# Decay attention: decay on the diagonal blocks by a table, off the diagonal by factors on the read and write lines

**Trace summary.** The page is one execution under the profiler, slowest core; times in us unless marked ns, Lnnn a source line. Parts: engine busy times, 40 slices in busy tenths (PEclk is TensorE's granted clock), DMA queues, the critical chain, the costliest instruction groups (busy, mean ns, idle before and its releaser), DMA issues. The chain is left out here.

```text
span 5848.3 us, 94053 instructions
## 1 busy us (share of the span) xinstructions
PE 4866.3 (83%) x29708; PEld 2466.9 (42%) x29708; DVE 3629.9 (62%) x7306; ACT 3322.5 (57%) x5310; POOL 1362.7 (23%) x1404
## 2 busy tenths in 40 slices
PE   6999768569988957857888758799999999999677
PEld 2222258524444427842222236344344344344355
DVE  5444454477777775347777762476777777776661
ACT  5999644425555553427888622565655665655422
POOL 1111045424434405532333126100000000000046
PEclk8999879779999978979999967899999999999777
DMA  3222121213333312132232223200000000000222
GB/s 82 65 65 62 43 56 39 66 56 90 90 91 93 90 45 58 39 86 54 50 66 52 69 55 50 52 1 0 0 0 0 0 0 0 0 0 0 69 40 43
DMA packets 227983, 265.40 MB, mean 45 GB/s; under 512 B 36842, under 2 KB 194378, under 8 KB 221320
## 3 DMA queue, kind: packets, MB, share of 16 engines
q1 hardware_dynamic: 184276, 194.85, 12.6%
q0 software_dynamic: 43392, 66.57, 6.3%
HBM read 163.86 MB, written 96.65 MB: 45 GB/s over the span
## 5 line engine op out<-in xcount | busy, mean ns | idle before, releaser
L3938 ACT ACTIVATE prob_wide<-slot_wide 128x1024 f32<-128x1024 f32 x512 | 497.3, 1026 | 182.6 <-PE slot_wide L3826 182.5
L2166 ACT ACTIVATE prob_decay<-slot_decay 128x640 f32<-128x640 f32 x512 | 358.8, 705 | 343.2 <-PE slot_decay L2013 341.9
L990 ACT ACTIVATE prob_rms<-slot_rms 128x1024 f32<-128x1024 f32 x512 | 504.1, 1092 | 54.6 <-PE slot_rms L833 52.3
L2500 DVE TENSOR_TENSOR slot_decay<-slot_decay,dtab_decay 128x512 f32<-128x512 f32 (+3 forms) x1024 | 453.9, 493 | 129.6 <-PE slot_decay L1992 109.6
L990 ACT ACTIVATE prob_relative<-slot_relative 128x1024 f32<-128x1024 f32 x512 | 497.8, 1048 | 48.5 <-PE slot_relative L833 47.0
L3826 PE MATMUL slot_wide<-qT_wide,kT_wide 64*128 64x512 f32 x2048 | 510.5, 617 | 8.0 <-ACT prob_wide L3938 8.0
L3274 POOL DMA_INDIRECT xg_choice_b<-xn_rows_choice_b,ids_choice_b x64 | 61.1, 954 | 1924.2 <-DVE ids_choice_b L3540 1905.3
L3840 PE MATMUL obank_wide<-prob_wide,v_wide 128*64 128x512 f32 x2048 | 467.7, 598 | 15.3 <-issue 11.6
L1355 DVE TENSOR_TENSOR prob_relative<-prob_relative,rtab_relative 128x1024 f32<-128x1024 f32 (+1 forms) x256 | 395.2, 1549 | 132.2 <-ACT prob_relative L990 124.0
L3914 ACT ACTIVATE rinv_wide<-rbank_wide 128x512 f32<-128x512 f32 x128 | 76.4, 597 | 481.0 <-PE rbank_wide L3851 481.0
L4008 DVE TENSOR_TENSOR sums_wide<-sums_wide,prob_wide 128x1024 f32<-128x1024 f32 x256 | 312.7, 1221 | 15.1
(11 more groups left out here) (858 smaller groups left out, 10378.7 us busy)
## 6 DMA issues: line engine op xcount, KB each, us to landing
scratch_decay<-parts_decay SPq DMA_DIRECT2D x192, 128.0 KB, 2.4
qst_decay<-scratch_decay SPq DMA_DIRECT2D x128, 128.0 KB
scratch_rms<-parts_rms SPq DMA_DIRECT2D x96, 128.0 KB, 2.4
kst_rms<-scratch_rms POOLq DMA_DIRECT2D x96, 128.0 KB, 5.4
kst_decay<-scratch_decay SPq DMA_DIRECT2D x192, 64.0 KB
kin_decay<-scratch_decay SPq DMA_DIRECT2D x192, 64.0 KB
scratch_relative<-parts_relative SPq DMA_DIRECT2D x96, 128.0 KB, 2.4
kst_relative<-scratch_relative POOLq DMA_DIRECT2D x96, 128.0 KB, 6.2
```

The lines of the kernel that those rows point to most:

```text
L990: nc.scalar.activation(prob[:, Q % 2, p:G:2, at:at + m], slot[:, u % 3].rearrange("p (k c) -> p k c", k=2)[:, :, 0:m], ACT.Exp).then_inc(e ...
L2166: nc.scalar.activation(prob[:, Q % 2, j, 0:c1 - c0], slot[:, u % 3, c0:c1], ACT.Exp).then_inc(exp_done, 1)
L2500: last = nc.vector.tensor_tensor(sl, sl, dtab[:, h, 0:m], ALU.mult)
L3938: nc.scalar.activation(prob[:, Q % 2, u % 4, :], slot[:, u % 2, :], ACT.Exp).then_inc(exp_done, 1)
```

**Old kernel.**

| | before |
|---|---|
| time, median of 3 runs | 5854.44 us (5849.51 to 5864.74) |
| the profiled execution | 5850.39 us, span 5848.3 us |
| loop of the decay stage | about 1254 to 2095 us of the span, 16 batches |
| DMA in that loop | 87 to 96 GB/s, 30 to 34% of the engines |
| write of one 128 KB part to DRAM, issue to landing | 2.4 us |
| DMA issues for one batch | 12 writes, 44 stacks |

**Task.**

```python
def _L0_attn_b_ref(x, w_qkv, b_qkv, w1_write, w2_write, w1_read, w2_read, w_out, b_out, decay_logits, bias_scale):
    ...                                            # B, T, D = 16, 512, 128; H = 16 heads, dh = 8
    std_logits = jnp.einsum('bhqd,bhkd->bhqk', q, k) * scale
    write_lines = exterior(w1, w2)                 # 6 numbers for each token and head
    read_lines = exterior(r1, r2)
    J_write = jnp.einsum('bthi,ij->bthj', write_lines, _J6)
    incidence = jnp.einsum('bqhp,bkhp->bhqk', read_lines, J_write)
    decays = jax.nn.sigmoid(decay_logits)          # one for each head
    diffs = pos[:, None] - pos[None, :]
    past = diffs > 0
    weights = decays[:, None, None] ** diffs_pos[None] * past[None].astype(x.dtype)
    bias = incidence * weights[None] * bias_scale[None, :, None, None]
    logits = std_logits + bias
    logits = jnp.where(causal_mask[None, None], -jnp.inf, logits)
    attn = jax.nn.softmax(logits, axis=-1)
    out = jnp.einsum('bhqk,bhkd->bqhd', attn, v).reshape(B, T, D)
    return out @ w_out.T + b_out
```

**Patch.** Off the diagonal the decay from key k to query q is the product of a factor on the query (a power of the distance from the end of the key's block) and one on the key (within its block). VectorE now multiplies the transposed read and write lines by these factors (768 columns of queries, one stretch for each key block that has queries after it, and 512 columns of keys), and VectorE and ScalarE split the faded lines into three bf16 parts too (steps FADE and FADE_MID, at units 20 to 23). The faded products lie in rows of their own of the same key stack, so one key stack serves scores, plain lines and faded lines, and three query stacks (qst, qin, qfar) with zeros elsewhere choose among them. Lines take 6 rows for a head in place of 8. Stacks are moved for eight heads at a time, and the product with the table is left for the two diagonal blocks of a unit. The size sums on GpSimd move from unit 17 to 11. There are 21 writes and 26 stacks for a batch.

```diff
-        WRITTEN = 16 * 3
+        STACKED = 16 * 13
+        WRITTEN = (16 * 3, 16 * 4)
+        HALF = H // 2
+        LC = 6
+        LR = H * LC
         SR = NP * DH
-        KR = 2 * SR if decay else SR + 12 if relative else SR
+        FR = SR + NP * LC
+        KR = FR + NP * LC
         KS = KR + 3
+        QF = (0, 3 * P, 5 * P)
+        QV, KV = 6 * P, 3 * P
...
-            "decay": dict(line=(3, 4), qkv=(6, 7, 8, 9), cross=5, norms=9, root=(13, 15), lnexp=14, ext=16, size=17,
-                          turn=(12, 14, 19, 21), mid=1, o3=10, z=16, y=23, peak=22, bound=24, o=(18, 25, 30), lag=2,
+            "decay": dict(line=(3, 4), qkv=(6, 7, 8, 9), cross=5, norms=9, root=(13, 15), lnexp=14, ext=16, size=11,
+                          turn=(12, 14, 19, 21), mid=1, o3=10, z=16, y=23, peak=22, bound=24, fade=(20, 22), o=(18, 25, 30), lag=2,
                           lead=0),
...
             # SyncE
+                def write(i):
+                    d = DH if i < 2 else LC
+                    for j, dst in key_planes(scr[i], d) if i % 2 else query_planes(scr[i], d):
+                        sp.dma_start(dst, part(i, j)).then_inc(scr_written[i], 16)
+                def write_far(i):
+                    for j, dst in key_planes(far_scr[1], LC) if i else query_planes(far_scr[0], LC):
+                        sp.dma_start(dst, far_part(i, j)).then_inc(far_written[i], 16)
+                def stack_queries(g, st, r0, area, d, m):
+                    heads = slice(HALF * g, HALF * g + HALF)
+                    src = area[0:2 * d, heads, :].unsqueeze(1).to_broadcast([2 * d, 2, HALF, m])
+                    sp.dma_start(st[r0:r0 + 4 * d, heads, :], src).then_inc(stacked[g], 16)
+                    src = area.rearrange("(j d) h t -> j d h t", j=3)[0:3:2, :, heads, :]
+                    sp.dma_start(st[r0 + 4 * d:r0 + 6 * d, heads, :], src).then_inc(stacked[g], 16)
+                def stack_keys(g, r0, area, d):
+                    heads = slice(HALF * g, HALF * g + HALF)
+                    src = area[0:2 * d, heads, :].unsqueeze(0).to_broadcast([2, 2 * d, HALF, S])
+                    sp.dma_start(kst[r0:r0 + 4 * d, heads, :], src).then_inc(stacked[g], 16)
+                    sp.dma_start(kst[r0 + 4 * d:r0 + 6 * d, heads, :], area[2 * d:4 * d, heads, :]
+                                 ).then_inc(stacked[g], 16)
...
                     if step == "STACK":
-                        for l in range(NL):
-                            for i in (2 * l, 2 * l + 1):
-                                sp.wait_ge(parts_ready, at["parts", i])
...
-                            for g in range(2 if l < NL - 1 else NG):
-                                for k in range(0 if g >= 2 else l, l + 1):
-                                    for side in range(2):
-                                        if g == 0:
-                                            sp.wait_ge(scr_written[2 * k + side], at["written"])
-                                        if k == 0 and side == 0 and not at_start(b, -1):
-                                            sp.wait_ge(s_filled, at["used", g])
-                                        stack(g, k, side)
+                        for i in range(2):
+                            sp.wait_ge(parts_ready, at["parts", i])
+                            if i == 0 and not at_start(b, -1):
+                                for g in range(2):
+                                    sp.wait_ge(stacked[g], at["read"])
+                            write(i)
+                        for i in range(2):
+                            sp.wait_ge(scr_written[i], at["written", i])
+                        if not at_start(b, -1):
+                            sp.wait_ge(s_filled, at["used", 0])
+                        stack_scores(0)
+                        for i in (2, 3):
+                            sp.wait_ge(parts_ready, at["parts", i])
+                            write(i)
+                        sp.wait_ge(faded_split, at["faded", 0])
+                        write_far(0)
...
+                        for i in range(2):
+                            sp.wait_ge(scr_written[2 + i], at["written", i])
+                        stack_lines(0)
+                        sp.wait_ge(faded_split, at["faded", 1])
+                        write_far(1)
+                        for i in range(2):
+                            sp.wait_ge(far_written[i], at["written", i])
+                        stack_far(0)
+                        if not at_start(b, -1):
+                            sp.wait_ge(s_filled, at["used", 1])
+                        stack_scores(1)
+                        stack_lines(1)
+                        stack_far(1)
...
             # TensorE, step I
                         if kp == 0 and j == 0:
-                            pe.wait_ge(stacked[g], (b + 1) * STACKED)
+                            pe.wait_ge(stacked[g // 2], (b + 1) * STACKED)
                         slot_free(pe, b, u)
                         for kb in blocks(kp):
                             q0, at, m = span(kb)
+                            if m > P:
+                                nc.tensor.matmul(
+                                    slot[:, u % 3, at + P:at + m], kst[:, h, kb * P:(kb + 1) * P],
+                                    qfar[:, h, QF[kb]:QF[kb] + m - P], start=True, stop=False, skip_group_check=True)
                             last = nc.tensor.matmul(
-                                slot[:, u % 3, at:at + m], kin[:, h, kb * P:(kb + 1) * P],
-                                qst[:, h, q0:S], start=True, stop=False, skip_group_check=True)
+                                slot[:, u % 3, at:at + P], kst[:, h, kb * P:(kb + 1) * P],
+                                qin[:, h, q0:q0 + P], start=m == P, stop=False, skip_group_check=True)
                         last.then_inc(i_filled, 1)
...
             # ScalarE
+                    if step == "FADE":
+                        i = a[0]
+                        act.wait_ge(turn_drained, n * PARTS + (3 + i))
+                        if not at_start(b, -1):
+                            act.wait_ge(far_written[i], n * WRITTEN[i])
+                        nc.scalar.copy(far_part(i, 0), far_value(i)).then_inc(faded_high, 1)
+                    if step == "FADE_MID":
+                        i = a[0]
+                        act.wait_ge(faded_rest, n * 2 + (i + 1))
+                        nc.scalar.copy(far_part(i, 1), far_value(i)).then_inc(faded_mid, 1)
...
             # VectorE
+                        if i == 2:
+                            dve.wait_ge(sums_ready, n + 1)
+                            for kb in range(3):
+                                m = KV - kb * P
+                                nc.vector.tensor_tensor(far_value(0)[:, QF[kb]:QF[kb] + m],
+                                                        turned(b, i)[:, (kb + 1) * P:S], qfade[0:LR, 0:m], ALU.mult)
+                        if i == 3:
+                            nc.vector.tensor_tensor(
+                                far_value(1).rearrange("p (b k) -> p b k", k=P),
+                                turned(b, i).rearrange("p (b k) -> p b k", k=P),
+                                kfade[0:LR].unsqueeze(1).to_broadcast([LR, TPB, P]), ALU.mult)
...
+                    if step == "FADE":
+                        i = a[0]
+                        dve.wait_ge(faded_high, n * 2 + (i + 1))
+                        nc.vector.tensor_tensor(far_value(i), far_value(i), far_part(i, 0), ALU.subtract
+                                                ).then_inc(faded_rest, 1)
+                    if step == "FADE_MID":
+                        i = a[0]
+                        dve.wait_ge(faded_mid, n * 2 + (i + 1))
+                        nc.vector.tensor_tensor(far_part(i, 2), far_value(i), far_part(i, 1), ALU.subtract
+                                                ).then_inc(faded_split, 1)
+                        dve.wait_ge(faded_split, n * 2 + (i + 1))
...
                     if step == "I":
                         u = a[0]
                         h, g, kp, j = unit(u)
                         dve.wait_ge(i_filled, b * UNITS + (u + 1))
-                        for kb in blocks(kp):
-                            q0, at, m = span(kb)
-                            sl = slot[:, u % 3, at:at + m]
-                            last = nc.vector.tensor_tensor(sl, sl, dtab[:, h, 0:m], ALU.mult)
-                        last.then_inc(biased, 1)
+                        q0, at, m = span(blocks(kp)[0])
+                        step = S - at
+                        own = slot[:, u % 3, at:at + 2 * step].rearrange("p (a c) -> p a c", a=2)[:, :, 0:P]
+                        nc.vector.tensor_tensor(own, own, dtab[:, h, :].unsqueeze(1).to_broadcast([P, 2, P]), ALU.mult
+                                                ).then_inc(biased, 1)
```

(160 more changed lines are left out.)

445 lines of the change are left out of this document (125 added, 320 removed).

**Effect.** Change in run time: +6.4%.

The changed kernel took 6231.55 us (median of 8 runs, 6221.69 to 6242.93) against 5856.88 us before: 1.0641 of its time, 95% interval 1.0627 to 1.0655. It is 375 us slower, where 63 us were forecast (5920 us).

The account below looks back on a forecast made before the run. TensorE was taken to set the loop's pace, with the transfer chain before each batch's first unit deciding: 6 to 8 us added, 3 won back, taken as +4.5 in each of 15 batches, near +68 us; predicted 5920 us, range 5800 to 6000.

Parts of the forecast that it names:

- a chain of transfers in front of each batch's first unit: Writes, stacks and landings before a batch's first matmul: 17 us, perhaps 19, against 11 before; 6 to 8 us added.
- the price of a landing: Wait at a batch's start for faded-key writes and for faded stacks to land: 2.4 us each, two counted.
- The prediction's allowance of 19 us for larger transfers: Transfers before a batch's first unit: 17 us by issues and landings, perhaps 19 with larger transfers.
- The gain: Lighter VectorE work in the decay stage's loop shortens TensorE's waits for the table product: at most 3 to 4 us a batch.
- the 12.5 us that were counted: VectorE's relief per batch: some 18 us leave with the smaller table product, about 5.5 return for splitting faded lines.
- the 5.8 us: Idle time a batch of the score matmuls' weight loads behind the table product, 93.1 us over sixteen batches.
- The direction: The whole kernel gets slower: chance 0.66, against 0.24 faster and 0.10 same.

**Why the prediction was wrong.**

The prediction was slower by 63 us (5920 us), by a chain of transfers in front of each batch's first unit; measured were 375 us.

**The main cause: half of each batch's stacked bytes ride on two of 16 DMA engines, and TensorE waits for them.** Merging transfers gave two of every four an outermost dimension of two, 1008 of 2088 KB for each half of the heads, and behind them the DMA share stands at 0.13 and 51 GB/s. TensorE waits some 20 us at the start of each batch, and a batch that took 52.6 us before takes 76. With the same bytes spread over more engines, at the price of six more issues, the kernel took 6048.09 in place of 6231.55 us. With an eighth of the bytes in the narrow form (outermost dimension of two) it took 5923.32 us. With an eighth of the bytes and the spread form together, the four loops give the price: seven eighths of the bytes cost 276 us of the loop in the narrow form and 81 us spread, so 196 of the 354 us by which the loop grew are the price of the two engines (taking the spread form's own 37 us as the same at any size).

What this trace shows is also what the Trainium skill states, in "DMA: Bandwidth & Descriptors", section "Why a DMA increments its semaphore by 16 and not by 1": a transfer uses the largest number of engines up to 16 that divides the slowest dimension (not of size one) of both sides. The traces agree: two engines busy (a share of 0.13) in the stretch behind the stacks whose source has an outermost two, and 0.49 once it has none.

**The step that failed: the price of a landing.** From the moment when a batch's last part is split, the prediction counted 19 issues of 0.64 us and two landings of 2.4 us, 17 to 19 us until TensorE's first matmul. Measured were 33.0 us (1539.5 to 1572.4). The issues held, with 12.2 us; a third landing, of the plain lines' writes, was not counted and is 1.7 us of waiting. But the landing of the 96 KB writes of faded keys was 6.5 us, with line stacks on two engines ahead of them, and the other, of 720 KB of faded stacks, was 12.6 us: 19.1 us in place of 4.8. With the bytes spread over more engines the same two took 2.3 and 7.0 us. The 2.4 us were a median over writes of 128 KB, with up to 16 pieces under way at once in the trace before; nothing in the row spoke of another form or a busy queue. The prediction's allowance of 19 us for larger transfers had no term for the bytes either: the faded stacks before the first unit move 720 KB at once, and spread over more engines they still left 9.6 us of waiting a batch.

**The gain had the wrong sign.** The prediction gave 3 to 4 us a batch back, because TensorE waited 5.8 us a batch behind the product with the table. VectorE did become lighter, from 39.8 us in a 52 us window to 31.2 us a batch, if by less than the 12.5 us that were counted: the product's busy time fell from 453.9 to 219.0 us over the stage, 14.7 us a batch where 18 were counted, as two products in a row overlap (1024 of 493 ns on average were 453.9 us busy). But the added splits stand together at units 19 to 23, ahead of the residual's update. With only the score stacks moved, so that no stack held TensorE up, the kernel took 5921.95 us: its loop 890.8 us against 839.0, some 3.5 us a batch more, not less. The waits of TensorE's matmuls for the product fell there from 31.1 to 10.0 us over the loop (those of its weight loads, on which the 5.8 us rest, from 92.1 to 75.0), but the waits for the residual's update rose from 21.4 to 42.3 us and those for exponentials from 14.4 to 42.1. At each wait for the update, most of them 3.05 us, the granted clock falls for 3 us or more to 0.50, the 1.2 GHz level. Leaving the faded splits out as well took 2.4 us a batch away. VectorE's sum over a batch said nothing of that: waits at a few places decided.

**The parts in sum.** Of the 354 us by which the loop grew, 300 are TensorE's waits for stacks; about as much as the remaining 54 (52) is left when no line stack is moved. The stage starts its loop 14 us later, which the prediction left out. Two slips in its working are small: 6 to 8 us added and 3 won back make 3 to 5 us a batch, of which it took 4.5, and of the six writes that it lets follow the last part before the change the first begins 1.2 us ahead of it (1451.5 against 1452.7). What held: the direction, and that the chain into the first unit, not an engine's busy time, sets the period.

**Open.** That the lighter table product is worth 3 to 4 us a batch once neither the splits nor the chain is in the way was not shown: the run without splits had a new wait of 3.3 us a batch at the batch's start, and less that wait its loop is an estimated 2.2 us a batch below the kernel before. How the cost of the splits divides between VectorE and ScalarE, and the 37 us that the spread form cost with few bytes, were not taken apart.

**What to carry to other kernels.**

Merging transfers saves issues of 0.4 to 0.8 us each, but look at the outermost dimension of each side of the merged transfer: a broadcast of two copies or a pick of two planes put 1 MB of each half's 2 MB on two engines here, and a DMA share standing at 2/16 is how the profile shows it. A landing is not a constant: price it by its bytes over the engines that carry it, plus what lies ahead in the queue. When work is taken from an engine that is not the bottleneck and some put back elsewhere, ask which instruction that the bottleneck waits for now stands behind it.

**What the runs showed of the hardware.**

- One DMA engine moved a piece of 8,192 bytes in 311 ns, 26.3 GB/s, while two were under way; two of them together gave 51 GB/s. The Trainium skill's "DMA: Bandwidth & Descriptors", section "Specifications", has about 27 GiB/s (29 GB/s) for an engine; the measured rate is 9% below that.
- A piece took longer when more were under way: 12,288 bytes a median of 464 ns with two and 785 ns with 9 to 16, 8,192 bytes 311 and 436 ns. Why was not tried.
- Narrow transfers can be free: 16 of 64 KB a batch on two engines left the kernel before at 1.0007 of its time, because their later landing (the queue waits 3.4 in place of 0.8 us a time) was waited for by almost nothing else.
- With only the score stacks moved, a wait of 3.05 us of TensorE was followed by two stretches of 1.5 us at a granted clock of 0.50; behind the 1.56 us at the same place in the kernel before the clock stayed at 1.00.
